# A CIN layer on one core: the sum over d as three rounded products two blocks on, six banks, and another split of the blocks between ScalarE and VectorE

## What was changed

The sum over d was one f32 product of o1t (128 x 128) with 320 columns, after group 7 of the next block. It becomes three f32r products (o1h with xh, o1h with xl, o1l with xh) after group 1 of the block after that. ScalarE rounds o1t to o1h and x to the high part of xe, GpSimd subtracts to get the low parts, and the diagonal xd is now filled from xe in SBUF. The ring has six banks instead of five; the sixth is lent to layer 2's sum. ScalarE takes groups 0, 2, 4, 6 and 8, VectorE the odd ones, and the short group of three fields comes first. VectorE keeps four sums in place of two, and starts three of them from ScalarE's group 0; GpSimd adds the four at full width. The store of the layer 1 sums is issued ahead of the pair loads; the pairs' first factors are held once, and loaded in parts.

```diff
+SHORT = F - 4 * (NQ - 1)
+ACT_GROUPS = (0, 2, 4, 6, 8)
+NK = len(ACT_GROUPS)
+RING = 6
 ZR = 3
 POOL_OPS = 6
 SLOTS = BPC * NQ
 
 
 def fields_of(q):
-    return range(4 * q, min(4 * q + 4, F))
+    return range(max(4 * q + SHORT - 4, 0), 4 * q + SHORT)
...
-DVE_PAIRS = {slot: (n - 1) % NZ for n, slot in enumerate((0, 5, 7, 10, 15, 17, 20))}
+DVE_PAIRS = {(7 * n + 1) // 2: (n - 1) % NZ for n in range(NZ)}
 PE_PAIRS = {slot + 8: t for slot, t in DVE_PAIRS.items() if t < NT}
 PE_PAIRS[30] = NT
-PE_G = 7
-PE_LAYER2 = {9 + n: range(5 * n, min(5 * n + 5, F)) for n in range(8)}
+PE_G = 1
+PE_LAYER2 = {14 + n: range(5 * n, min(5 * n + 5, F)) for n in range(8)}
...
-ACT_Y2 = 17
-ACT_WEIGHTS = {0: (3, 4, 5), 1: (6,), 3: (7,), 4: (8, 9)}
-DVE_WEIGHTS = {2: 6, 5: 8}
-ACT_G = 8
+ACT_Y2 = 22
+ACT_WEIGHTS = {0: (3,), 1: (4, 5), 3: (6, 7), 5: (8, 9)}
+DVE_WEIGHTS = {4: 6, 6: 8}
+ACT_SUM = 5
+ACT_COPY = 3
+ACT_X = (22, 12)
...
+def ring():
+
+    bank, user, last, turn = [], [], {}, 0
+    for g in range(NB * NQ):
+        b = g // NQ
+        if turn == RING - 1 and any(end <= b < end + 3 for end in ENDS):
+            turn = 0
+        bank.append(turn)
+        user.append(last.get(turn))
+        last[turn] = g
+        turn = (turn + 1) % RING
+    return bank, user
+
+
+BANK, USER = ring()
+LENT = [max(g for g in range(end * NQ) if BANK[g] == RING - 1) for end in ENDS]
...
-        ones = sb("ones", [128, BPC])
-        xn = sb("xn", [128, NB, F])
-        xd = sb("xd", [128, 2, BPC, GB, FX])
-        xa = sb("xa", [128, 2, FORMS, CH])
+        xn = sb("xn", [128, 2, BPC, F])
+        xd = sb("xd", [128, 2, 2, BPC, GB, FX], f32r)
+        xe = sb("xe", [128, 2, 2, BPC, FX], f32r)
+        xa = sb("xa", [128, FORMS, CH])
...
-        acc = sb("acc", [128, 2, 2, S])
-        o1t = sb("o1t", [128, 2, S])
+        acc = sb("acc", [128, 2, 4, S])
+        o1t = sb("o1t", [128, S])
+        o1h = sb("o1h", [128, S], f32r)
+        o1l = sb("o1l", [128, S], f32r)
...
-        y2_p = ctx.enter_context(nc.psum_tensor("y2_p", [128, HB], f32))
+        y2_p = p_p[RING - 1]
...
-                sp.dma_start(xa[:, c % 2, :, :], xq[:, :, cols]).then_inc(xa_in[c % 2], 16)
                 for t in range(NT):
-                    sp.wait_ge(z_ready, made(st - 1, t))
+                    k = t // 2
+                    sp.wait_ge(z_ready, made(st - 1, 2 * k + 1))
+                    if t % 2 == 0:
+                        sp.dma_start(xa[:, k, :], xq[:, k, cols]).then_inc(xa_in[k], 16)
                     sp.dma_start(xs[:, t, :], xp[:, t, cols]).then_inc(xs_in[t], 16)
...
+            def load_rows(c):
+
+                if c >= 2:
+                    sp.wait_ge(mac_done, macs((c - 1) * BPC * NQ - 1))
+                    sp.wait_ge(t_ready, taken((c - 1) * BPC * NQ - 1))
+                    sp.wait_ge(xl_ready, c - 1)
+                sp.dma_start(xn[:, c % 2, :, :], xt[:, c * BPC:(c + 1) * BPC, :]).then_inc(xn_in[c % 2], 16)
 
             def load_diagonal(c):
                 if c == 0:
-                    sp.wait_ge(ones_set, 2)
+                    sp.wait_ge(xd_set, 3)
                 if c >= 2:
                     sp.wait_ge(g_summed, (c - 1) * BPC)
+                sp.wait_ge(xl_ready, c + 1)
                 for b in range(GB):
-                    sp.dma_start(xd[D * b:D * b + D, c % 2, :, b, 0:F],
-                                 xt[D * b:D * b + D, c * BPC:(c + 1) * BPC, :]).then_inc(xd_in[c % 2], 16)
+                    sp.dma_start(xd[D * b:D * b + D, c % 2, :, :, b, :].bitcast(f32),
+                                 xe[D * b:D * b + D, c % 2, :, :, :].bitcast(f32)).then_inc(xd_in[c % 2], 16)
...
             for c in range(2, NCH):
-                load_pairs(LEAD + c)
+                load_rows(c)
+                if (c - 1) * BPC in ENDS:
+                    store_y1(ENDS.index((c - 1) * BPC))
+                if c + 1 < NCH:
+                    load_pairs(LEAD + c + 1)
                 load_diagonal(c)
...
+            def low_sum(b):
+
+                pool.wait_ge(o1h_ready, b + 1)
+                pool.wait_ge(pool_done, (b + 1) * POOL_OPS + 1)
+                if b:
+                    pool.wait_ge(g_summed, b)
+                pool.tensor_tensor(o1l[:, :], o1t[:, :], o1h[:, :].bitcast(f32), ALU.subtract).then_inc(o1l_ready, 1)
+                pool.wait_ge(o1l_ready, b + 1)
+
+            def low_x(c, sums):
+
+                pool.wait_ge(xh_ready, c + 1)
+                pool.wait_ge(pool_done, sums)
+                pool.tensor_tensor(xe[:, c % 2, 1, :, 0:F], xn[:, c % 2, :, :],
+                                   xe[:, c % 2, 0, :, 0:F].bitcast(f32), ALU.subtract).then_inc(xl_ready, 1)
+                pool.wait_ge(xl_ready, c + 1)
...
             for b in range(NB):
                 n = b * POOL_OPS
-                pool.wait_ge(t_ready, 4 * b + 2)
-                pool.tensor_tensor(su[:, :], tm[:, 0, :], tm[:, 1, :], ALU.add).then_inc(pool_done, 1)
+                pool.wait_ge(t_ready, NK * b + 3)
+                pool.tensor_tensor(su[:, :], tm[:, 1, :], tm[:, 2, :], ALU.add).then_inc(pool_done, 1)
+                if b:
+                    low_sum(b - 1)
+                if b == 0 or b == 3:
+                    low_x(b // 3, n + 1)
+                elif b % BPC == 1 and 0 < b // BPC < NCH - 1:
+                    low_x(b // BPC + 1, n + 1)
...
                 pool.wait_ge(pool_done, n + 3)
+                pool.wait_ge(mac_done, (b + 1) * ND)
+                pool.tensor_tensor(su[:, :], su[:, :], acc[:, b % 2, :, :].rearrange("p a s -> p (a s)"),
+                                   ALU.add).then_inc(pool_done, 1)
+                pool.wait_ge(pool_done, n + 4)
                 pool.tensor_tensor(hs[:, :, :].rearrange("p a s -> p (a s)"), su[:, 0:2 * S], su[:, 2 * S:4 * S],
                                    ALU.add).then_inc(pool_done, 1)
-                if b == NB - 1:
-                    break
-                pool.wait_ge(pool_done, n + 4)
-                pool.wait_ge(mac_done, (b + 1) * ND)
-                pool.tensor_tensor(hs[:, :, :], hs[:, :, :], acc[:, b % 2, :, :], ALU.add).then_inc(pool_done, 1)
                 pool.wait_ge(pool_done, n + 5)
-                if b >= 2:
-                    pool.wait_ge(g_summed, b - 1)
-                pool.tensor_tensor(o1t[:, b % 2, :], hs[:, 0, :], hs[:, 1, :], ALU.add).then_inc(pool_done, 1)
+                pool.tensor_tensor(o1t[:, :], hs[:, 0, :], hs[:, 1, :], ALU.add).then_inc(pool_done, 1)
...
             def scale_group(b, q):
 
                 g, k = b * NQ + q, ACT_GROUPS.index(q)
-                if b:
-                    act.wait_ge(pool_done, (b - 1) * POOL_OPS + max(k, 1))
+                if b and k == 0:
+                    act.wait_ge(mac_done, (b - 1) * ND + 4)
+                elif b:
+                    act.wait_ge(pool_done, (b - 1) * POOL_OPS + max(k - 1, 1))
                 elif k == 0:
                     act.wait_ge(w0_ready, 3)
                 act.wait_ge(p_ready, g + 1)
                 for j, i in enumerate(fields_of(q)):
-                    mul = act.activation(tm[:, k, S * j:S * j + S], p_p[g % RING][:, S * j:S * j + S], ACT.Copy,
-                                         scale=xn[:, b, i:i + 1])
+                    mul = act.activation(tm[:, k, S * j:S * j + S], p_p[BANK[g]][:, S * j:S * j + S], ACT.Copy,
+                                         scale=xn[:, b // BPC % 2, b % BPC, i:i + 1])
                 mul.then_inc(t_ready, 1)
+
+            def high_sum(b):
+
+                act.wait_ge(pool_done, (b + 1) * POOL_OPS)
+                if b:
+                    act.wait_ge(g_summed, b)
+                    act.wait_ge(o1l_ready, b)
+                act.activation(o1h[:, :], o1t[:, :], ACT.Copy).then_inc(o1h_ready, 1)
+
+            def high_x(c):
+
+                act.wait_ge(xn_in[c % 2], (c // 2 + 1) * 16)
+                if c >= 2:
+                    act.wait_ge(xd_in[c % 2], c // 2 * 16 * GB)
+                act.activation(xe[:, c % 2, 0, :, 0:F], xn[:, c % 2, :, :], ACT.Copy).then_inc(xh_ready, 1)
...
+                    if q == ACT_COPY and b >= 2:
+                        if b == 2:
                             for k in range(NW):
                                 act.wait_ge(w1l_ready[k], 1)
-                        copy_g(b - 1)
+                        copy_g(b - 2)
+                    if q == ACT_SUM and b:
+                        high_sum(b - 1)
+                    if slot == 5 and c == 0:
+                        high_x(0)
+                    if slot == ACT_X[c > 0] and c + 1 < NCH:
+                        high_x(c + 1)
...
-                    src, dst = p_p[g % RING][:, S * j:S * j + S], acc[:, b % 2, n % 2, :]
+                    src, dst = p_p[BANK[g]][:, S * j:S * j + S], acc[:, b % 2, n % 4, :]
                     if n == 0 and b >= 2:
-                        dve.wait_ge(pool_done, (b - 2) * POOL_OPS + 5)
```

(173 more changed lines are left out.)

## The computation

```python
x0 = x; xk = x
for idx, s in enumerate([128, 128, 128]):
    w = weights[idx].reshape(39, fk, s)
    out = jnp.einsum('bid,bjd,ijs->bsd', x0, xk, w) + biases[idx][None, :, None]
    outs.append(out); xk = out
return jnp.sum(jnp.concatenate(outs[1:], axis=1), axis=-1)
```

## The kernel as it stood

| what | before |
|---|---|
| median of 3 executions (range) | 1222.61 us (1221.84 to 1225.43) |
| profiled execution, its own time | 1223.38 us |
| its span in the trace | 1221.6 us |
| TensorE (PE) busy | 1198.2 us, 98% |
| TensorE weight loads (PEld) busy | 903.2 us, 74% |
| VectorE (DVE) busy | 996.6 us, 82% |
| ScalarE (ACT) busy | 678.1 us, 56% |
| GpSimd (POOL) busy | 868.7 us, 71% |
| granted TensorE clock | 0.999 of full speed |
| chain that ended last | PE 95%, DVE 3%, issue 1%, DMA 1% |

### Its profile

The page is one execution under the profiler, slowest core; times in us unless marked ns, Lnnn a source line. Parts: engine busy times, 40 slices in busy tenths (PEclk is TensorE's granted clock), DMA queues, the critical chain, the costliest instruction groups (busy, mean ns, idle before and its releaser), DMA issues.

```text
span 1221.6 us, 18915 instructions
## 1 busy us (share of the span) xinstructions
PE 1198.2 (98%) x4853; PEld 903.2 (74%) x4853; DVE 996.6 (82%) x3233; ACT 678.1 (56%) x2252; POOL 868.7 (71%) x807
## 2 busy tenths in 40 slices
PE   4999999999999999999999999999999999999998
PEld 3677777777777777777777777777777777777776
DVE  6889988888896499888888987498888889987384
ACT  3456666655564266665555665266655555665263
POOL 5578777777786287777777877277777778777273
PEclk9999999999999999999999999999999999999999
DMA  8553332223332132122333312221222333212000
GB/s 228 160 164 92 107 95 68 88 91 91 91 91 60 37 96 65 45 76 89 91 92 91 91 39 68 82 65 44 82 89 91 91 91 91 67 45 73 12 1 3
DMA packets 77225, 98.74 MB, mean 81 GB/s; under 512 B 26356, under 2 KB 36180, under 8 KB 76860
## 3 DMA queue, kind: packets, MB, share of 16 engines
q1 hardware_dynamic: 75612, 96.46, 26.6%
q10 hardware_dynamic: 1504, 1.07, 0.3%
HBM read 96.44 MB, written 1.05 MB: 80 GB/s over the span
## 4 chain that ended last, share of the span: by engine, by line
PE 95%; DVE 3%; issue 1%; DMA 1%; ACT 0%; SPq 0%; DVEq 0%; ACTq 0%
PE p L557 23%; PE p L558 23%; PE p L559 23%; PE o_p L535 14%; PE g_p L574 6%; PE y_p L587 5%; DVE acc L463 1%; PE y_p L611 1%; PE o_p L529 1%; DVE zb L430 1%; DMA gs<-xr 1%; DVE z L438 0%; DVE w1l L192 0%; DVE acc L459 0%; ACT tm L356 0%
## 5 line engine op out<-in xcount | busy, mean ns | idle before, releaser
L463 DVE SCALAR_TENSOR_TENSOR acc<-p,xn,acc 128x128 f32<-128x128 f32 x2692 | 744.4, 341 | 188.2 <-PE p L559 187.3
L356 ACT ACTIVATE tm<-p,xn 128x128 f32<-128x128 f32 x2044 | 582.5, 368 | 504.3 <-PE p L559 476.0
L557 PE MATMUL p<-w1h,o0h 128*128 128x512 f32 (+1 forms) x1280 | 596.3, 466 | 4.8 <-ACT o0h L338 1.8
L301 POOL TENSOR_TENSOR su<-su,tm 128x512 f32<-128x512 f32 x255 | 375.0, 1470 | 235.4 <-ACT tm L356 228.0
L559 PE MATMUL p<-w1h,o0l 128*128 128x512 f32 (+1 forms) x1280 | 499.3, 390 | 0.0
L558 PE MATMUL p<-w1l,o0h 128*128 128x512 f32 (+1 forms) x1280 | 499.0, 390 | 0.0
L557 PEld LDWEIGHTS p<-w1h,o0h 128*128 128x128 f32 x1280 | 241.0, 188 | 100.6 <-issue 24.6
L558 PEld LDWEIGHTS p<-w1l,o0h 128*128 128x128 f32 x1280 | 241.9, 189 | 92.5 <-issue 44.3
L559 PEld LDWEIGHTS p<-w1h,o0l 128*128 128x128 f32 x1280 | 240.5, 188 | 52.2
L295 POOL TENSOR_TENSOR su<-tm 128x512 f32<-128x512 f32 x128 | 187.6, 1465 | 53.8 <-ACT tm L356 50.2
L535 PE MATMUL o_p<-z,w0s 128*128 128x512 f32 (+2 forms) x408 | 199.2, 573 | 12.6 <-DVE z L438 12.5
(11 more groups left out here) (31 smaller groups left out, 253.8 us busy)
## 6 DMA issues: line engine op xcount, KB each, us to landing
xs<-xp SPq DMA_DIRECT2D x186, 256.0 KB, 8.6
xa<-xq SPq DMA_DIRECT2D x31, 768.0 KB, 9.0
xb<-xr SPq DMA_DIRECT2D x31, 304.0 KB
xd<-xt SPq DMA_DIRECT2D x256, 9.8 KB, 1.7
w2s<-w SPq DMA_DIRECT2D x1, 2496.0 KB, 9.6
gs<-w SPq DMA_DIRECT2D x9, 256.0 KB, 6.4
xn<-xt SPq DMA_DIRECT2D x1, 2184.0 KB, 8.8
xs<-xp SPq DMA_DIRECT2D x2, 384.0 KB
```

Source lines behind the costliest of these rows:

```text
L301: pool.tensor_tensor(su[:, :], su[:, :], tm[:, k, :], ALU.add).then_inc(pool_done, 1)
L356: mul = act.activation(tm[:, k, S * j:S * j + S], p_p[g % RING][:, S * j:S * j + S], ACT.Copy, scale=xn[:, b, i:i + 1])
L463: dve.scalar_tensor_tensor(out=dst, in0=src, scalar=xn[:, b, i:i + 1], in1=dst if n else b1row[:, :], op0=ALU.mult, op1=ALU.add)\
L557: pe.matmul(dst, high, wh, start=True, stop=False)
```

## Measured

About level: a run takes 0.34% more time than it did.

The changed kernel takes 1228.42 us (median of 8 executions, 1226.95 to 1229.46) against 1223.82 us for the kernel before, measured beside it (median of 8, 1221.55 to 1228.46). The ratio is 1.0034, 95% interval 1.0018 to 1.005: slower by about a third of a per cent, where 1211 us was forecast.

What follows compares the result with a forecast made beforehand. TensorE, busy 98% of the span, was taken to set the pace. 1222.6 - 12 (sum over d) + 1 (end) = 1211.6 us, with perhaps 1 us from the opening; predicted 1211 us, 8 in 10 between 1205 and 1220.

Steps and rivals of the forecast that it cites:

- GpSimd keeps up: GpSimd, per block: 6.8 us plus about 0.73, 0.46 and 0.15 makes 8.1 of 9.4 us, so it should keep up.
- Two blocks on: GpSimd's results for the sum over d: wanted two blocks later, given as why GpSimd should keep up.
- the sum over d is cheaper: TensorE's sum over d: three products take 0.44 us against about 0.535, saving 0.095 us a block, 12 us over 128.
- The rival named in the forecast: TensorE's short products: 0.19 us weight loads bind them, 0.035 us more a block, about 1228 us; slower given 0.08.
- The 1 us that lighter VectorE work might give in the opening: Opening of the kernel: lighter VectorE work may give 1 us, beyond the sum of 1211.6 us.
- the end: End of the kernel: three more short VectorE steps in the chain, each near 0.30 us, add about 1 us.

## Looking back

### Why the prediction was wrong

**The main cause.** TensorE waits once a chunk of four blocks, 0.54 us, 16.4 us in all, for GpSimd's low part of the fourth block's sum. The wait eats what the cheaper sum over d gives. With the sum asked for two groups later, layer 2's batches moved along, and nothing taken from any engine's work, the kernel took 1207.73 us in place of 1228.42; this wait is 16.4 of the 20.7 us. The part is late because two of GpSimd's operations in the short first block of the next chunk collide with VectorE's pair products (z) and take 0.77 us longer together (the halving addition 1.07 instead of 0.74 us, the next block's first addition 1.74 instead of 1.30). With the pair products moved out of that block the kernel took 1210.95 us and the wait was gone, with the sum where the change put it.

**The step that failed: GpSimd keeps up.** It was reasoned that GpSimd needs 8.1 us of a block's 9.4, and that results wanted two blocks later leave room. The load was about right: a plain chunk, one without layer 2's batches, has GpSimd busy 31.5 us, 7.9 a block. The room was wrong, in two ways:

- The 9.4 us is a mean over the whole run, with layer 2's batches in it. A plain chunk takes 34.9 us, 8.7 a block, in blocks of 7.25, 10.35, 10.05 and 7.25. For the two short ones (fourth, then first) GpSimd needs 8.0 and 9.8 us, from the first addition of a block to that of the next (607.79, 615.78 and 625.60 us in the trace of the changed kernel).
- "Two blocks on" was read as two blocks of time. The sum's last operand from VectorE comes only after a block ends, and the products stand two groups into the block after next, so about 8.5 us are left for the last groups' scaling, the wide addition, the halving, the sum o1t, ScalarE's rounding, the next block's first addition and the low part o1l. Without collisions this chain ended 0.4 us ahead of the product that needs it; with 0.77 us of collisions it ended about 0.4 us behind.

Durations were taken from means over a whole run. The mean of the first addition (1.40 us after) hides 1.30 alone and 1.74 in a collision; which blocks hold the long ones decides.

**Right: the sum over d is cheaper.** Forecast 0.095 us a block, measured 0.104: old product and a 512-column one 0.772 us, the three new ones and a 512-column one 0.667, less 0.001 by which that one is shorter. That is 13 us over 128 blocks. A plain chunk took 34.89 us before and, with the sum asked for two groups later and so without the wait, 34.33: some 18 us in all. The 5 us beyond the sum over d are spread over the other products, whose starts lie 0.2325 us apart on average there and 0.2338 before. No run tells why. The rival named in the forecast, that weight loads bind the short products and bring the time to about 1228 us, did not happen; that the measured time lies there too is chance. The 1 us that lighter VectorE work might give in the opening did not show: the first group starts 15.3 us into the span, 15.4 before.

**Mis-sized: the end.** Three short steps were forecast at about 1 us. From the last group's start to the end of the span it went from 17.5 to 20.6 us, 3.1 more. Of these, 2.3 us lie ahead of the last sum over d, where beside the steps GpSimd comes last: VectorE waits for GpSimd's halved sum, as this row of the changed kernel's timeline shows:

```profile
1210.07 0.43 DVE L582 TENSOR_TENSOR hs<-hs,acc 128x256 f32<-128x256 f32 x1 [0.68 <-POOL hs L356]
```

The three products of that sum cost 0.4 us more than the one before, and the last layer 2 products 0.5 (10.8 against 10.3 us). TensorE's granted clock had fallen to the lower of its two levels (0.50, 1.2 GHz) while the engine stood idle for 2.9 us, and the three products start 0.43 and 0.27 us apart, not 0.14. The kernel before made its last sum, at 1207.14 us, still at the upper level (1.00, 2.4 GHz). Both stretches, after and before (length, busy us of PE, PEld, DVE, ACT and POOL, granted clock, DMA share, GB/s):

```profile
1211.00:1213.00 2.00, 1.17 (x3) 0.77 (x3) 0.31 (x2) 0.40 (x1) 0.00 (x0) 0.50 0.00 0
1205.00:1208.00 3.00, 0.81 (x2) 0.30 (x2) 1.95 (x7) 0.02 (x1) 0.72 (x1) 1.00 0.00 0
```

**Missed: layer 2's batches.** Each of the three in mid-kernel starts 0.93 us late, 2.8 us in all: the copy of the last sums stands on ScalarE behind a group that TensorE had just finished.

```profile
388.82 1.14 ACT L408 ACTIVATE tm<-p,xn 128x128 f32<-128x128 f32 x4 [1.30 <-PE p L642]
...
389.84 0.45 ACT L433 ACTIVATE gs<-g_p 128x320 f32<-128x320 f32 x1
390.34 1.07 PE L669 MATMUL p<-gs,w2s 128*128 128x320 f32 x3 [0.93 <-ACT gs L433]
```

**The sum that happened:** about -18 us in the products, +16.4 for the late remainder, +2.8 before layer 2, +3.1 at the end: +4.3, beside a measured +4.6.

### What to carry to other kernels

When a change hands TensorE's result path to another engine, lay out the chain from last operand to first use in the shortest blocks of the schedule, with the durations that hold there; a mean load of 90% with a mean block says nothing of a miss of half a microsecond. Before taking work away from the late engine, see whether the consumer can ask later: two groups later gave 20 us, while leaving out half of one addition gave only 11. Moving an operation ahead in a queue can put another engine's latency into the loop, which here cost 32 us.

### What was not expected of the hardware

VectorE's pair products, with both inputs in SBUF, and GpSimd's additions hold each other up: a pair product takes 0.68 us alone and 1.65 us when it starts just behind a GpSimd subtraction, and GpSimd's additions go from 1.30 to 1.74 us behind one:

```profile
618.19 1.27 POOL L315 TENSOR_TENSOR zr<-zb,zr 12x512 fp32r<-12x512 f32 x1
618.36 1.65 DVE L510 TENSOR_TENSOR z<-xs,xa 128x512 f32<-128x512 f32 x1
```

The later starter pays for what is left of the other, less about 0.14 us: here 1.10 us of the subtraction were left, and 1.65 is 0.68 plus 1.10 less 0.13, though that subtraction covers only 12 partitions. The 1.74 and 1.07 us of GpSimd's two longer operations come out the same way. VectorE's accumulations, which read PSUM and, beside the scale factors, one SBUF input, show no such effect (341 ns mean where they overlap a GpSimd operation, 343 where they don't). The pair products' mean rose from 810 to 1029 ns as GpSimd's share went from 71% to 82%.

The Trainium skill says so in "SBUF — State Buffer", section "Who interferes with whom": a VectorE instruction with two SBUF inputs contends with a GpSimd instruction that reads SBUF, and one with at most one SBUF input, outside the 2-port perf modes, does not contend with GpSimd. The same page of the Trainium skill, section "SBUF: two separate sides", adds that whichever of the two starts first gets the shared ports for the whole instruction. The trace agrees, with the 1.65 and 1.74 us rows and the 341 and 343 ns above; only the last 0.14 us or so of the first one's length are not paid.
